# A perceiver layer with routed experts: down weights in 16 KB runs, and the tile that they multiply turned on VectorE

## The chip, the core and the metric

The kernel runs on one core of one Trainium2 chip. The metric is the time on the device, in microseconds (us), of one execution of the whole program; the time given for a kernel is the median of its runs.

## The reference

A layer of three residual blocks works on 256 tokens of 512 numbers, all in float32:

```python
x = x + cross_attention(layernorm(x), ctx)     # ctx: 25088 x 512
x = x + self_attention(layernorm(x))           # 16 heads of 64
x = x + ffn(layernorm(x))

def ffn(x):                                    # H = 512, I = 1024, E = 32
    shared = silu(x @ shared_gate) * (x @ shared_up) @ shared_down
    e = argmax(x @ gate_w)                     # one expert for each token
    xs = x * sigmoid(max(x @ gate_w))
    routed[t] = silu(xs[t] @ gate[e]) * (xs[t] @ up[e]) @ down[e]
    return shared + routed
```

The change is in the last block. Each of the 32 experts has a gate and an up matrix of 512 x 1024 and a down matrix of 1024 x 512, 2 MB each; the shared expert has three of the same sizes.

## The kernel before

The cross attention over the 25088 rows and the self attention come first, and take the time up to about 770 us. Then the tokens are routed. The kernel loads all 32 experts in order, whether tokens chose them or not, and gives each a tile of 32 slots (SLOT = 32). A matmul with a selection matrix, `tokens_to_slots` (L808 to L817), copies the tokens of eight experts at a time into their slots; it reads the token rows with a step of 4 elements (`every_fourth`, L302).

One expert (L839 to L888) goes like this. The 1024 columns of the gate matrix are taken as four blocks of 256 (JG = 4, GW = 256), and each block is multiplied in its own group of 32 columns of TensorE, so the four results lie under each other: row 32j + s of PSUM bank 0 holds slot s and the 256 inner numbers of block j (L846). The up matrix goes the same way into bank 1 (L852). ScalarE makes silu of the first (L1060), VectorE multiplies it by the second into `hh`, 128 x 256 (L1385). The down matmul needs the inner index on the partitions and the slots along the row. So TensorE transposes `hh` in two halves, the even and the odd columns (L865), into bank 2, and ScalarE copies them into `hh_t` (L1065). Eight down matmuls follow (L876), four side by side, and leave four partial sums of 32 slots in bank 3. VectorE copies them into `dd` (L1397), and a matmul with the mask `scat`, which VectorE makes from the slot of each token (L1391), adds them to the rows of the right tokens in banks 4 and 5 (L886).

The order in which the partitions hold the inner index must be the same in `hh_t` and in the down matrix. Before, partition 32j + q holds rows 256j + 2q and 256j + 2q + 1 for each j of 0 to 3: four runs of two rows, 4 KB each, in every partition (L294, L363). The gate and up matrices lie in one run of 16 KB in each partition.

The shared expert is cut into chunks: eight for gate and eight for up (`shared_chunk`, L782), each 128 inner numbers for all 256 tokens, and eight down parts (`shared_down`, L824). Its weights have the same layouts as an expert's, so its chunks pick columns that fit the down layout: a step of 2 elements (L794). Chunks 0 and 1 run before the first expert; the table `shared_work` (L280) puts the others between the steps of experts 0 to 6, one after the up matmuls, one after the transposes, the rest after the down matmuls. Experts 8 to 31 run in loops over a ring of three buffers for each of the three matrices.

Every load is issued by SyncE, on one queue, in an order written out by hand (L402 to L439): before each it waits until TensorE has finished with the buffer (`gate_done`, `up_done`, `down_done`), so a wait holds back all loads behind it. The gate load of expert 9 (L425, issued at L392) waits for the gate matmul of expert 7. In the last expert TensorE runs 48 small warming matmuls ahead of the down matmuls (L870, `keep_warm` at L492) and 20 ahead of the scatter. Each engine runs its instructions in order; ScalarE's `gather` (L1056) fetches the slots of the next expert into `xg` once the transposes, and so the up matmuls, are done with it.

Of the kernel before, what the change touches and what calls it, by code (L numbers as in the profile page):

```python
# [10 lines left out]
ACT = mybir.ActivationFunctionType  # L11
# [56 lines left out]
def perceiver_layer(nc, a):  # L68
    with ExitStack() as ctx:
# [73 lines left out]
        xg = place("xg", [P, HC, SLOT])  # L143
        sg = place("sg", [P, GW])
        hh = place("hh", [P, GW])
        hh_t = place("hh_t", [P, 2, P])
        dd = place("dd", [P, D])
        scat_at = cursor[0]
        scat = place("scat", [P, NQ])
# [90 lines left out]
        y_ready yt_in_psum yt_ready logits_in_psum maxlog_ready token_scale_ready onehot_ready ranks_in_psum  # L240
        sh_gate_in_psum sh_up_in_psum sh_silu_ready sh_h_ready sh_down_done
        gsel_ready gather_in_psum gather_ready slotrep_ready slotrow_in_psum slotrow_ready
        xg_ready gate_done silu_ready up_done h_ready ht_in_psum ht_ready down_done d_ready scat_ready
        scatter_done overflow_known out_ready
        """.split()
        s = {n: ctx.enter_context(nc.semaphore(n)) for n in names}
# [44 lines left out]

        def down_runs(w):

            return w.rearrange("(j p m) n -> p j (m n)", j=JG, m=2)  # L294

        def flat(t):
            return t[:, :, :].rearrange("p c n -> p (c n)")

        def down_flat(t):
            return t[:, :, :].rearrange("p (j m) n -> p j (m n)", m=2)  # L300

        def every_fourth(t, k, c):  # L302

# [4 lines left out]
        def _(sp):  # L308
# [46 lines left out]
            def load_expert(k, g, u, d):  # L355
                sp.dma_start(flat(wg[k]), g).then_inc(gw_loaded[k], 16)
                sp.dma_start(flat(wu[k]), u).then_inc(uw_loaded[k], 16)
                sp.dma_start(down_flat(wd[k]), d).then_inc(dw_loaded[k], 16)

            def expert_weights(e):  # L360
                return (a["r_gate"][bass.ds(e, 1)].rearrange("a (p c) n -> p (a c n)", c=HC),
                        a["r_up"][bass.ds(e, 1)].rearrange("a (p c) n -> p (a c n)", c=HC),
                        a["r_down"][bass.ds(e, 1)].rearrange("a (j p m) n -> p (a j) (m n)", j=JG, m=2))  # L363

            sp.wait_ge(s["c2s_in_psum"], QT)
            load_expert(0, runs(a["s_gate"]), runs(a["s_up"]), down_runs(a["s_down"]))
# [3 lines left out]
            g1, u1, d1 = expert_weights(1)  # L370
            g2, u2, d2 = expert_weights(2)
            sp.wait_ge(s["va_in_psum"], 4)
            sp.dma_start(down_flat(wd[2]), d1).then_inc(dw_loaded[2], 16)
            sp.wait_ge(s["ao_in_psum"], 2)
            sp.dma_start(flat(wg[2]), g1).then_inc(gw_loaded[2], 16)
            sp.dma_start(flat(wu[2]), u1).then_inc(uw_loaded[2], 16)
# [2 lines left out]
            def next_expert(e, k, done):  # L379

                g, u, d = expert_weights(e)
                sp.wait_ge(s["gate_done"], done)
                sp.dma_start(flat(wg[k]), g).then_inc(gw_loaded[k], 16)
                sp.wait_ge(s["up_done"], done)
                sp.dma_start(flat(wu[k]), u).then_inc(uw_loaded[k], 16)
                sp.wait_ge(s["down_done"], done)
                sp.dma_start(down_flat(wd[k]), d).then_inc(dw_loaded[k], 16)


            def gate_of(e, k, done):  # L390
# [6 lines left out]

            def down_of(e, k, done):
                sp.wait_ge(s["down_done"], done)
                sp.dma_start(down_flat(wd[k]), expert_weights(e)[2]).then_inc(dw_loaded[k], 16)  # L400

            gate_of(4, 1, done=1)  # L402
            up_of(2, 1, done=1)
# [17 lines left out]
            sp.wait_ge(s["sh_up_in_psum"], IC)  # L421
            sp.dma_start(flat(wu[0]), expert_weights(8)[1]).then_inc(uw_loaded[0], 16)
            sp.wait_ge(s["sh_down_done"], 1)
            sp.dma_start(down_flat(wd[0]), expert_weights(8)[2]).then_inc(dw_loaded[0], 16)
            gate_of(9, 1, done=8)  # L425
            up_of(9, 1, done=7)
            down_of(9, 1, done=7)
# [16 lines left out]
            with sp.If(more > 0):  # L444
                with sp.Fori(0, OV) as o:
                    e = sp.value_load(eo_i[0:1, bass.ds(o, 1)], min_val=0, max_val=E - 1)
                    sp.wait_ge(s["down_done"], o + E)
                    g_w, u_w, d_w = expert_weights(e)
                    sp.dma_start(flat(wg[0]), g_w).then_inc(gw_loaded[0], 16)
                    sp.dma_start(flat(wu[0]), u_w).then_inc(uw_loaded[0], 16)  # L450
                    sp.dma_start(down_flat(wd[0]), d_w).then_inc(dw_loaded[0], 16)
            for t in range(QT):
                sp.wait_ge(s["out_ready"], t + 1)
                sp.dma_start(a["out"].rearrange("a (t p) d -> p (a t) d", p=P)[:, t, :], x[:, t, :]).then_inc(s["out_stored"], 16)
# [31 lines left out]
        def _(pe):  # L486
# [295 lines left out]
            def shared_chunk(i):  # L782

                gate, o = i < IC, i % IC
                if i == 3:
                    pe.wait_ge(s["slotrow_ready"], 1)
                if i >= 4 and i - 2 < IC:
                    pe.wait_ge(s["sh_silu_ready"], i - 1)
                if i - 2 >= IC:
                    pe.wait_ge(s["sh_h_ready"], i - 1 - IC)  # L790
                if i == IC:
                    pe.wait_ge(uw_loaded[0], 16)
                for c in range(HC):
                    last = mm(ps[:, shared_bank(i), 0:NQ], (wg if gate else wu)[0][:, c, o // 2 * GW + o % 2:(o // 2 + 1) * GW:2], y_t[:, c, :],  # L794
                              start=(c == 0), stop=(c == HC - 1))
                last.then_inc(s["sh_gate_in_psum"] if gate else s["sh_up_in_psum"], 1)

# [41 lines left out]
            def expert(n, gate_w, gate_sem, gate_rnd, k, rnd, first=False, last_one=False, shared=()):  # L839

                pe.wait_ge(s["xg_ready"], n + 1)
                pe.wait_ge(gate_sem, gate_rnd)
                for c in range(HC):
                    for j in range(JG):

                        last = mm(ps[j * SLOT:(j + 1) * SLOT, 0, 0:GW], xg[:, c, :], gate_w[:, c, j * GW:(j + 1) * GW],  # L846
                                  start=(c == 0), stop=(c == HC - 1))
                last.then_inc(s["gate_done"], 1)
                pe.wait_ge(uw_loaded[k], rnd)
                for c in range(HC):  # L850
                    for j in range(JG):
                        last = mm(ps[j * SLOT:(j + 1) * SLOT, 1, 0:GW], xg[:, c, :], wu[k][:, c, j * GW:(j + 1) * GW],  # L852
                                  start=(c == 0), stop=(c == HC - 1))
                last.then_inc(s["up_done"], 1)
                if first:

                    pe.wait_ge(s["slotrep_ready"], 1)
                    for t in range(QT):
                        last = pe.transpose(ps[:, 7, t * P:(t + 1) * P], slot_rep[:, t, :], ident[:, :])
                    last.then_inc(s["slotrow_in_psum"], 1)  # L860
                for kind, i in shared[:1]:
                    shared_part(kind, i)
                pe.wait_ge(s["h_ready"], n + 1)
                for m in range(2):
                    last = pe.transpose(ps[:, 2, m * P:(m + 1) * P], hh[:, m:GW:2], ident[:, :])  # L865
                last.then_inc(s["ht_in_psum"], 1)
                for kind, i in shared[1:2]:
                    shared_part(kind, i)
                if last_one:
                    keep_warm(48, 6)  # L870
                pe.wait_ge(s["ht_ready"], n + 1)
                pe.wait_ge(dw_loaded[k], rnd)
                for m in range(2):
                    for j in range(JG):

                        last = mm(ps[j * SLOT:(j + 1) * SLOT, 3, :], hh_t[:, m, j * SLOT:(j + 1) * SLOT],  # L876
                                  wd[k][:, 2 * j + m, :], start=(m == 0), stop=(m == 1))
                last.then_inc(s["down_done"], 1)
                for kind, i in shared[2:]:
                    shared_part(kind, i)  # L880
                if last_one:
                    keep_warm(20, 6)
                pe.wait_ge(s["d_ready"], n + 1)
                pe.wait_ge(s["scat_ready"], n + 1)
                for t in range(QT):
                    last = mm(ps[:, 4 + t, :], scat[:, t * P:(t + 1) * P], dd[:, :], start=first, stop=True,  # L886
                              skip_group_check=True)
                last.then_inc(s["scatter_done"], 1)  # L888
# [27 lines left out]
        def _(act):  # L916
# [141 lines left out]
            def expert(n, more=True, shared=()):  # L1058
                act.wait_ge(s["gate_done"], n + 1)
                act.activation(sg[:, :], ps[:, 0, 0:GW], ACT.Silu).then_inc(s["silu_ready"], 1)  # L1060
                for kind, i in shared[:1]:
                    if kind == "mid" and i < IC:
                        shared_silu(i)
                act.wait_ge(s["ht_in_psum"], n + 1)
                act.activation(hh_t[:, :, :].rearrange("p m n -> p (m n)"), ps[:, 2, 0:2 * P], ACT.Copy).then_inc(s["ht_ready"], 1)  # L1065
                if more:

                    gather(n + 1)
                for kind, i in shared[1:]:
                    if kind == "mid" and i < IC:  # L1070
                        shared_silu(i)
# [26 lines left out]
        def _(dve):  # L1098
# [283 lines left out]
            def expert(n, first=False, shared=()):  # L1382
                dve.wait_ge(s["silu_ready"], n + 1)
                dve.wait_ge(s["up_done"], n + 1)
                dve.tensor_tensor(hh[:, :], sg[:, :], ps[:, 1, 0:GW], ALU.mult).then_inc(s["h_ready"], 1)  # L1385
                if first:
                    dve.wait_ge(s["slotrow_in_psum"], 1)
                    dve.tensor_copy(slot_row[:, :], ps[:, 7, 0:NQ]).then_inc(s["slotrow_ready"], 1)
# [83 lines left out]
```

## Time and profile before

| | us |
|---|---|
| median of 3 runs | 1248.23 |
| lowest, highest run | 1245.89, 1248.48 |
| profiled execution, its own time | 1245.71 |
| its span, first to last instruction | 1243.8 |

Over the whole span TensorE is busy 1112.1 us (89%), VectorE 579.0, ScalarE 392.5, GpSimd 3.5. In a profile, PE is TensorE's matmuls, PEld its weight loads, DVE VectorE, ACT ScalarE, SP SyncE; L876 is line 876 of the kernel. PEclk is the clock that TensorE was granted, as a share of full speed. A form such as 128x256 is partitions x elements. One float32 matmul of the program shows as two records.

### The profile page before, as it was taken

To read this page: it belongs to the slowest core of one execution; us is meant where nothing else is said; L and a number is where in the kernel's file an instruction comes from. 1 tells how busy PE (TensorE), PEld (TensorE's weight loads), DVE (VectorE), ACT (ScalarE), POOL (GpSimd) and SP (SyncE) were. 2 spreads that over 40 slices of the span, in tenths; PEclk is the share of its full clock that TensorE was granted. 3 is DMA by queue.
4 is the path that set the end of the run, shared out by engine and by line. 5 is a ranking of instruction groups with operands and counts; after the bars stand their busy time and mean duration, and the time that the engine had idled before them with its cause. 6 is when DMAs were issued, how large, how long until landed. Compare 5 with 4: busy or idle time off the path is not lost.

```text
span 1243.8 us, 17657 instructions
## 1 busy us (share of the span) xinstructions
PE 1112.1 (89%) x7048; PEld 783.3 (63%) x7048; DVE 579.0 (47%) x955; ACT 392.5 (32%) x645; POOL 3.5 (0%) x20
## 2 busy tenths in 40 slices
PE   8999999999999999999999989999886556666666
PEld 8768888888888888888887846655532222222223
DVE  2367777777777777787754155311111000100001
ACT  1245545545545555555432144101110000000000
POOL 1000000000000000000000000000000000000000
PEclk9999999999999999999999999999998999888899
DMA  9258454554554554544606513899999999999996
GB/s 353 81 200 340 169 202 156 181 198 148 193 187 152 200 176 162 202 161 176 205 32 253 221 68 151 338 420 422 401 420 424 423 422 422 422 422 422 422 420 281
DMA packets 84783, 331.11 MB, mean 266 GB/s; under 512 B 3600, under 2 KB 3728, under 8 KB 75408
## 3 DMA queue, kind: packets, MB, share of 16 engines
q1 hardware_dynamic: 84752, 330.66, 68.3%
q8 instruction: 24, 0.39, 0.1%
q14 instruction: 7, 0.06, 0.0%
HBM read 330.12 MB, written 0.52 MB: 266 GB/s over the span
## 4 chain that ended last, share of the span: by engine, by line
PE 73%; SPq 16%; DMA 8%; DVE 2%; ACT 1%; issue 1%; DVEq 0%
SPq L392 11%; PE ps L537 7%; PE ps L538 7%; PE ps L558 7%; PE ps L539 7%; PE ps L560 7%; PE ps L559 7%; DMA wu<-in_r_up 5%; PE ps L546 3%; SPq L396 3%; DMA wd<-in_r_down 3%; PE ps L794 2%; PE ps L852 2%; PE ps L876 2%; PE ps L886 2%; PE ps L846 2%
## 5 line engine op out<-in xcount | busy, mean ns | idle before, releaser
L537 PE MATMUL ps<-ctt_hi,q_hi 128*128 128x512 f32 x392 | 156.9, 400 | 0.9 <-DVE gate L1220 0.9
L538 PE MATMUL ps<-ctt_lo,q_hi 128*128 128x512 f32 x392 | 152.8, 390 | 0.0
L539 PE MATMUL ps<-ctt_hi,q_lo 128*128 128x512 f32 x392 | 152.7, 390 | 0.0
L560 PE MATMUL ps<-nat_hi,pt_lo 128*128 128x512 f32 x392 | 152.7, 389 | 0.0
L558 PE MATMUL ps<-nat_hi,pt_hi 128*128 128x512 f32 x392 | 152.6, 389 | 0.1
L559 PE MATMUL ps<-nat_lo,pt_hi 128*128 128x512 f32 x392 | 152.5, 389 | 0.0
L1385 DVE TENSOR_TENSOR hh<-sg,ps 128x256 f32<-128x256 f32 x32 | 13.5, 421 | 247.6 <-PE ps L852 247.6
L1130 DVE TENSOR_TENSOR nat_lo<-nat,nat_hi 128x2048 fp32r<-128x2048 f32 x49 | 112.3, 2293 | 24.4 <-ACT nat_hi L930 24.4
L876 PE MATMUL ps<-wd,hh_t 128*32 128x512 f32 x512 | 78.9, 744 | 40.7 <-DMA wd<-in_r_down 38.3
L1125 DVE TENSOR_TENSOR ctt_lo<-ctt,ctt_hi 128x2048 fp32r<-128x2048 f32 x49 | 111.9, 2284 | 0.0
L940 ACT ACTIVATE pexp<-ps,st 128x512 f32<-128x512 f32 x98 | 66.6, 686 | 138.4 <-DVE st L1146 138.4
L1152 DVE SCALAR_TENSOR_TENSOR acc<-acc,st,ps 128x512 f32<-128x512 f32 x98 | 68.9, 745 | 70.3 <-PE ps L560 70.3
L852 PE MATMUL ps<-wu,xg 128*32 128x256 f32 x1024 | 64.7, 395 | 38.8 <-DMA wu<-in_r_up 38.8
L934 ACT ACTIVATE pt_hi<-ps 128x1024 fp32r<-128x1024 f32 x49 | 50.3, 1027 | 138.9 <-PE ps L546 138.9
L930 ACT ACTIVATE nat_hi<-nat 128x2048 fp32r<-128x2048 f32 x49 | 93.5, 1908 | 0.0
L926 ACT ACTIVATE ctt_hi<-ctt 128x2048 fp32r<-128x2048 f32 x49 | 93.4, 1906 | 0.0
L1060 ACT ACTIVATE sg<-ps 128x256 f32<-128x256 f32 x32 | 12.3, 384 | 246.0 <-PE ps L846 246.0
L1397 DVE COPY dd<-ps 128x512 f32<-128x512 f32 x32 | 22.1, 692 | 141.8 <-PE ps L876 141.8
L886 PE MATMUL ps<-dd,scat 128*128 128x512 f32 x128 | 68.1, 657 | 19.3 <-DVE dd L1397 19.3
L558 PEld LDWEIGHTS ps<-nat_hi,pt_hi 128*128 128x128 f32 x392 | 73.6, 188 | 15.4 <-issue 0.2
L539 PEld LDWEIGHTS ps<-ctt_hi,q_lo 128*128 128x128 f32 x392 | 73.6, 188 | 15.4
L560 PEld LDWEIGHTS ps<-nat_hi,pt_lo 128*128 128x128 f32 x392 | 73.6, 188 | 15.3
(252 smaller groups left out, 1364.2 us busy)
## 6 DMA issues: line engine op xcount, KB each, us to landing
wu<-in_r_up SPq DMA_DIRECT2D x32, 2048.0 KB, 30.2
wd<-in_r_down SPq DMA_DIRECT2D x32, 2048.0 KB, 33.9
wg<-in_r_gate SPq DMA_DIRECT2D x31, 2048.0 KB, 36.1
ctt<-in_ctx_t SPq DMA_DIRECT2D x49, 1024.0 KB, 5.1
nat<-in_ctx_rows SPq DMA_DIRECT2D x49, 1024.0 KB, 7.3
w_gate<-in_w_g_t SPq DMA_DIRECT2D x2, 1024.0 KB, 11.5
w_k<-in_w_k SPq DMA_DIRECT2D x1, 2048.0 KB, 14.0
w_v<-in_w_v SPq DMA_DIRECT2D x1, 2048.0 KB, 11.8
```

The source lines that it names most:

```text
L392: sp.dma_start(flat(wg[k]), expert_weights(e)[0]).then_inc(gw_loaded[k], 16)
L537: mm(o, qh, ctt_hi[par][:, c, :], start=(c == 0), stop=False)
L538: mm(o, qh, ctt_lo[par][:, c, :], start=False, stop=False)
L539: last = mm(o, ql, ctt_hi[par][:, c, :], start=False, stop=(c == HC - 1))
L558: mm(o, pt_hi[:, q, t, :], nat_hi[par][:, t, :], start=(t == 0), stop=False)
L559: mm(o, pt_hi[:, q, t, :], nat_lo[par][:, t, :], start=False, stop=False)
L560: last = mm(o, pt_lo[:, q, t, :], nat_hi[par][:, t, :], start=False, stop=(t == KT - 1))
L876: last = mm(ps[j * SLOT:(j + 1) * SLOT, 3, :], hh_t[:, m, j * SLOT:(j + 1) * SLOT], wd[k][:, 2 * j + m, :], start=(m == 0), stop=(m == 1))
L926: act.activation(ctt_hi[par][:, :, :], ctt[par][:, :, :], ACT.Copy).then_inc(s["ctt_hi_ready"], 1)
L930: act.activation(nat_hi[par][:, :, :], nat[par][:, :, :], ACT.Copy).then_inc(s["nat_hi_ready"], 1)
L1125: dve.tensor_tensor(ctt_lo[par][:, :, :], ctt[par][:, :, :], ctt_hi[par][:, :, :].bitcast(F32), ALU.subtract).then_inc(s["ctt_lo_ready"], 1)
L1130: dve.tensor_tensor(nat_lo[par][:, :, :], nat[par][:, :, :], nat_hi[par][:, :, :].bitcast(F32), ALU.subtract).then_inc(s["nat_lo_ready"], 1)
```

## The change

The down matrix is laid with eight rows in each partition, p*8 to p*8 + 7: one run of 16 KB (L294 and L363; the loads write the whole tile, `flat` in place of `down_flat`). For this, `hh_t` becomes 128 x 8 x 32: partition 32j + i, group m and slot s hold the inner number 256j + 8i + m. This is what a transpose of 32 x 32 blocks of `hh` gives when its columns are read in steps of 8, and VectorE's transpose does that straight from `hh`, after waiting for its own product. TensorE's two transposes, ScalarE's copy and their semaphore go; ScalarE waits for the up matmuls before it gathers the next slots. Eight down matmuls remain, one for each m, in the four column groups in turn. The shared expert's chunks read their gate and up weights with a step of 8 instead of 2.

```diff
-        hh_t = place("hh_t", [P, 2, P])
+        hh_t = place("hh_t", [P, IC, SLOT])
...
-            return w.rearrange("(j p m) n -> p j (m n)", j=JG, m=2)
+            return w.rearrange("(p m) n -> p (m n)", m=IC)
...
-                sp.dma_start(down_flat(wd[k]), d).then_inc(dw_loaded[k], 16)
+                sp.dma_start(flat(wd[k]), d).then_inc(dw_loaded[k], 16)
...
-                        a["r_down"][bass.ds(e, 1)].rearrange("a (j p m) n -> p (a j) (m n)", j=JG, m=2))
+                        a["r_down"][bass.ds(e, 1)].rearrange("a (p m) n -> p (a m n)", m=IC))
...
-                    last = mm(ps[:, shared_bank(i), 0:NQ], (wg if gate else wu)[0][:, c, o // 2 * GW + o % 2:(o // 2 + 1) * GW:2], y_t[:, c, :],
+                    last = mm(ps[:, shared_bank(i), 0:NQ], (wg if gate else wu)[0][:, c, o:FI:IC], y_t[:, c, :],
...
-                pe.wait_ge(s["h_ready"], n + 1)
-                for m in range(2):
-                    last = pe.transpose(ps[:, 2, m * P:(m + 1) * P], hh[:, m:GW:2], ident[:, :])
-                last.then_inc(s["ht_in_psum"], 1)
...
-                for m in range(2):
-                    for j in range(JG):
-
-                        last = mm(ps[j * SLOT:(j + 1) * SLOT, 3, :], hh_t[:, m, j * SLOT:(j + 1) * SLOT],
-                                  wd[k][:, 2 * j + m, :], start=(m == 0), stop=(m == 1))
+                for m in range(IC):
+                    j = m % JG
+                    last = mm(ps[j * SLOT:(j + 1) * SLOT, 3, :], hh_t[:, m, :], wd[k][:, m, :],
+                              start=(m < JG), stop=(m >= IC - JG))
...
-                act.wait_ge(s["ht_in_psum"], n + 1)
-                act.activation(hh_t[:, :, :].rearrange("p m n -> p (m n)"), ps[:, 2, 0:2 * P], ACT.Copy).then_inc(s["ht_ready"], 1)
                 if more:
 
+                    act.wait_ge(s["up_done"], n + 1)
                     gather(n + 1)
...
                 dve.tensor_tensor(hh[:, :], sg[:, :], ps[:, 1, 0:GW], ALU.mult).then_inc(s["h_ready"], 1)
+                dve.wait_ge(s["h_ready"], n + 1)
+                dve.transpose(hh_t[:, :, :], hh[:, :].rearrange("p (i m) -> p m i", m=IC)).then_inc(s["ht_ready"], 1)
```

## Rows read from the trace of the kernel before

**Rows 1.** Stretches: start:end, length, busy us (x instructions), PEclk, DMA share, GB/s.

```profile
785.85:887.05 101.20, 100.25 (x788) 58.73 (x784) 15.45 (x36) 11.92 (x35) 0.00 (x0) 1.00 1.00 412
...
921.58:1229.39 307.81, 198.75 (x1805) 75.84 (x1794) 28.92 (x63) 20.54 (x64) 0.00 (x0) 0.89 1.01 421
1229.39:1243.80 14.41, 9.97 (x122) 6.12 (x122) 2.66 (x5) 0.39 (x1) 0.00 (x0) 1.00 0.32 124
```

**Rows 2.** Timeline, TensorE: start, us, what, [idle before it <- releaser].

```profile
990.71 1.93 PE L852 MATMUL ps<-wu,xg 128*32 128x256 f32 x32 [1.65 <-DMA wu<-in_r_up]
...
995.87 1.92 PE L876 MATMUL ps<-wd,hh_t 128*32 128x512 f32 x16 [2.11 <-DMA wd<-in_r_down]
...
1005.60 3.34 PE L852 MATMUL ps<-wu,xg 128*32 128x256 f32 x32 [2.90 <-DMA wu<-in_r_up]
...
1229.39 1.93 PE L852 MATMUL ps<-wu,xg 128*32 128x256 f32 x32 [1.89 <-DMA wu<-in_r_up]
```

**Rows 3.** Transfers, 1094 to 1097 us (4 KB packets), then 1100 to 1107 (16 KB).

```profile
DMA packets 298, 1.21 MB, mean 404 GB/s; under 512 B 2, under 2 KB 2, under 8 KB 298
...
q1 hardware_dynamic: 298, 1.21, 101.1%
...
DMA packets 200, 3.01 MB, mean 431 GB/s; under 512 B 16, under 2 KB 16, under 8 KB 16
...
q1 hardware_dynamic: 200, 3.01, 101.3%
```

**Rows 4.** Stretches: one of gate and up loads (16 KB packets) alone.

```profile
966.00:972.50 6.50, 5.56 (x52) 2.11 (x52) 0.69 (x1) 0.00 (x0) 0.00 (x0) 1.00 1.00 426
```

**Rows 5.** Chain that ended last: start us, us, what; two shared chunks, a gather.

```profile
800.69 1.93 PE ps L794 x8
802.85 1.74 PE ps L794 x8
...
880.88 3.73 PE ps L815 x16
```

**Rows 6.** Weight loads by line: ns min/median/max; step 2, 4 and 1.

```profile
L794 PEld LDWEIGHTS ps<-y_t,wg x64: 194/197/205, 773.3 to 807.8; 128*128 128x128 f32 x64
...
L815 PEld LDWEIGHTS ps<-gsel,y x64: 307/329/329, 778.9 to 898.1; 128*128 128x128 f32 x64
...
L828 PEld LDWEIGHTS ps<-wd,h_t x32: 186/190/197, 845.3 to 878.1; 128*128 128x128 f32 x32
```

**Rows 7.** Timeline, SyncE's queue: two load issues (down of 8, gate of 9).

```profile
879.19 0.38 SPq L424 DMA_DIRECT2D wd<-in_r_down  x1
887.05 0.33 SPq L392 DMA_DIRECT2D wg<-in_r_gate  x1
```

**Rows 8.** Issues at 879.19 and 887.05: count, size, us to landing.

```profile
wd<-in_r_down SPq DMA_DIRECT2D x1, 2048.0 KB, 10.7
...
wg<-in_r_gate SPq DMA_DIRECT2D x1, 2048.0 KB, 7.7
```

**Rows 9.** Stretches: the 1.3 us around the issue at 887.05.

```profile
886.90:888.20 1.30, 1.30 (x32) 0.79 (x28) 0.00 (x0) 0.38 (x1) 0.00 (x0) 1.00 1.01 303
```

**Rows 10.** Timeline, all engines, the last expert's tail.

```profile
1231.46 0.42 DVE L1385 TENSOR_TENSOR hh<-sg,ps 128x256 f32<-128x256 f32 x1 [7.87 <-PE ps L852]
1231.80 0.35 DVE L1391 TENSOR_SCALAR scat<-slot_row,slot_tab 128x256 f32<-128x256 f32 x1
1231.94 0.51 PE L865 MATMUL ps<-ident,hh 128*128 128x128 f32 x2 [0.61 <-DVE hh L1385]
...
1232.28 2.84 PE L492 MATMUL ps<-identb 128*128 128x128 bf16 x48
1232.48 0.39 ACT L1065 ACTIVATE hh_t<-ps 128x256 f32<-128x256 f32 x1 [4.53 <-PE ps L865]
1235.05 1.92 PE L876 MATMUL ps<-wd,hh_t 128*32 128x512 f32 x16
...
1237.05 0.69 DVE L1397 COPY dd<-ps 128x512 f32<-128x512 f32 x1 [4.90 <-PE ps L876]
```

More of the change, by code:

```diff
@@ L242, in perceiver_layer @@
         gsel_ready gather_in_psum gather_ready slotrep_ready slotrow_in_psum slotrow_ready
-        xg_ready gate_done silu_ready up_done h_ready ht_in_psum ht_ready down_done d_ready scat_ready
+        xg_ready gate_done silu_ready up_done h_ready ht_ready down_done d_ready scat_ready
         scatter_done overflow_known out_ready
@@ L292, in down_runs @@
         def down_runs(w):
-            return w.rearrange("(j p m) n -> p j (m n)", j=JG, m=2)
+            return w.rearrange("(p m) n -> p (m n)", m=IC)
         def flat(t):
             return t[:, :, :].rearrange("p c n -> p (c n)")
-        def down_flat(t):
-            return t[:, :, :].rearrange("p (j m) n -> p j (m n)", m=2)
         def every_fourth(t, k, c):
@@ L372, in _ @@
             sp.wait_ge(s["va_in_psum"], 4)
-            sp.dma_start(down_flat(wd[2]), d1).then_inc(dw_loaded[2], 16)
+            sp.dma_start(flat(wd[2]), d1).then_inc(dw_loaded[2], 16)
             sp.wait_ge(s["ao_in_psum"], 2)
@@ L386, in next_expert @@
                 sp.wait_ge(s["down_done"], done)
-                sp.dma_start(down_flat(wd[k]), d).then_inc(dw_loaded[k], 16)
+                sp.dma_start(flat(wd[k]), d).then_inc(dw_loaded[k], 16)
             def gate_of(e, k, done):
@@ L399, in down_of @@
                 sp.wait_ge(s["down_done"], done)
-                sp.dma_start(down_flat(wd[k]), expert_weights(e)[2]).then_inc(dw_loaded[k], 16)
+                sp.dma_start(flat(wd[k]), expert_weights(e)[2]).then_inc(dw_loaded[k], 16)
             gate_of(4, 1, done=1)
@@ L423, in _ @@
             sp.wait_ge(s["sh_down_done"], 1)
-            sp.dma_start(down_flat(wd[0]), expert_weights(8)[2]).then_inc(dw_loaded[0], 16)
+            sp.dma_start(flat(wd[0]), expert_weights(8)[2]).then_inc(dw_loaded[0], 16)
             gate_of(9, 1, done=8)
@@ L450, in _ @@
                     sp.dma_start(flat(wu[0]), u_w).then_inc(uw_loaded[0], 16)
-                    sp.dma_start(down_flat(wd[0]), d_w).then_inc(dw_loaded[0], 16)
+                    sp.dma_start(flat(wd[0]), d_w).then_inc(dw_loaded[0], 16)
             for t in range(QT):
```

## The prediction, made before the changed kernel ran

> **What bounds the kernel now.** I first cut the expert stage into stretches and read each one's busy times and transfer rate. From 785.85 to 887.05 us TensorE is busy 100.25 of 101.20 us, while transfers run at 412 GB/s: both are full. From 921.58 to 1229.39 us TensorE is busy 198.75 of 307.81 us and the transfers stay at 421 GB/s: here the transfers alone set the time. The last 14.41 us move 124 GB/s and are a serial tail [rows 1]. TensorE's own order in the third stretch says the same: up and down matmuls each sit idle until a load lands [rows 2]. The up matmul starts at 990.71 and, 16 experts on, at 1229.39 [rows 2]: 238.68 / 16 = 14.918 us an expert, the time of three loads of 2 MB. So an edit pays there only if it makes a load shorter; TensorE's and ScalarE's time saved in that stretch becomes a longer wait.
>
> **Change 1, the down load in 16 KB runs.** Gate and up loads have 16 KB runs already, 128 packets each or 8 per DMA engine; the down load has 512 packets of 4 KB, 32 per engine. In three microseconds with nothing but 4 KB packets, 296 of them (298 less two semaphore writes) took 101.1% of 16 engines: 3000 x 16 x 1.011 / 296 = 164 ns each, 32 x 164 = 5.25 us a load. In seven microseconds of 16 KB packets, 184 (200 less 16) took 101.3%: 617 ns each, 8 x 617 = 4.93 us a load [rows 3]. The upper end of the gain is thus 0.31 us an expert. But 2 x 4.93 + 5.25 = 15.11 us is more than the 14.918 that an expert takes, since packets overlap a little where sizes change. The measured period gives the lower end: 14.918 - 3 x 4.93 = 0.12 us. By rate, a load at 426 GB/s takes 2.097 MB / 426 = 4.92 us [rows 4], and 14.918 - 3 x 4.92 = 0.16. I take 0.18, near the ends that rest on the period, since it counts everything. The up load that releases the last expert has 22 down loads (experts 9 to 30) before it in the stretch that only transfers bound: 22 x 0.18 = 4.0 us, with ends of 2.6 and 6.8.
>
> The Trainium skill's page "DMA: Bandwidth & Descriptors", section "Why small descriptors are slow (HBM only)", gives a packet a fixed extra of about three 32-byte bus beats: 4 KB would cost 131 beats and 16 KB 515, so a down load would shrink by 1.7%. As an estimate from that page alone this is 0.09 us a load and 1.9 us in all; the packet rows show 6%, the period over 2%.
>
> **Change 2, TensorE's stretch.** Until 887.05 SyncE waits for TensorE: there the gate load of expert 9 is issued, when the gate matmul of expert 7 ends, and the transfers' rate has just sunk to 303 GB/s [rows 7, 9]. So this moment limits what the shorter loads before it can give.
> It moves by two things. TensorE loses its two transposes: between two shared chunks they cost the 0.23 us from 802.62, where one chunk ends (800.69 + 1.93), to 802.85, where the next begins [rows 5]. Seven experts (0 to 6) lie before 887.05: -1.6 us.
> Against it stands an edit that looks like bookkeeping: the shared gate and up weights are now loaded into TensorE with a step of 8 elements instead of 2. Loads of 128x128 with step 1 take 190 ns, with step 2, 197 ns, both under the 256-column matmul (1.74 us for 8, 217 ns each); with step 4 (the token gather, L815) they take 329 ns and the sixteen take 3.73 us, 233 ns each [rows 5, 6]. Step 8 is not in the trace. Its ends are no loss (217 ns) and another doubling of the step's price, 2 x 233 = 466 ns. I take the nearest row, 233: 16 ns x 8 = 0.13 us a chunk, and 14 chunks (2 to 15) lie after the first request at 785.85: +1.8 us. The two chunks ahead of it would cost 0.3 us more at most; selection of tokens runs beside them.
> The Trainium skill's "SBUF — State Buffer", section "Door 1: The DMA port swizzle", speaks against the new step: reads keep full rate only while two or more fall in one 16-byte line, so four fp32 and more apart each access pays. By that rule steps 4 and 8 pay alike and 233 ns stands; no row here shows step 8.
> The request therefore moves by +0.2 us. The slowest DMA engine, however, was not idle at all: its down load of expert 8 landed at 879.19 + 10.7 = 889.9 and the next gate load at 887.05 + 7.7 = 894.75 [rows 7, 8], 4.9 us apart, a load's own time. It gains 7 x 0.18 = 1.3 us from the shorter loads (experts 2 to 8), until it too meets the gap. I take 0.8 us, with ends of 1.3 and, at 466 ns, a loss of 26 (below).
>
> **Change 3, the turn itself.** From the product's end to the down matmuls takes about 1.0 us where nothing lies between: transposes 0.51, copy 0.39 and handovers of 0.06 like the one from product to transposes. VectorE's transpose of 128x256 is not in the trace; its ends are a 128x256 pass from SBUF, 0.35 us, and twice that, as the 128x512 copy takes 0.69 [rows 10]. I take 0.45. It delays the scatter mask behind it by as much, and nobody waits for that until the down product has been copied. In the shared experts it is covered by two chunks (3.7 us), in the stretch that transfers bound by the wait for the down load, some 3 us after the up matmuls. Without that cover it would still be shorter than 1.0. ScalarE's gather of the next tokens moves ahead to the end of the up matmuls and is as well hidden. The down matmuls stay eight of the same shape, four column groups side by side. The gain here is 0 in both stretches.
>
> **The tail.** The last up load releases TensorE at 1229.39. Up matmuls, product (to 1231.88), transposes, 48 warming matmuls (1232.28 to 1235.1) and only then the down matmuls, 5.66 us after 1229.39 [rows 2, 10]. The last down load lands about 5.1 us after the up load (14.918 - 2 x 4.92), so warming and transposes hold the matmuls up, not the load. Afterwards warming starts with the end of the up matmuls at +2.0 and ends at about +4.8; the load lands at +4.9 and becomes the late one. 5.66 - 4.95 = 0.7 us gained; ends 0 and 0.9.
>
> **The sum.** 4.0 + 0.8 + 0.7 = 5.5 us. The profiled execution, 1245.71 us (span 1243.8 and 1.9 around it), becomes 1240.2. It is 2.5 us under the median of the runs, 1248.23; against that median the forecast is 1242.7 us.
>
> **Rivals.**
> A. *The transfers pay no less for 16 KB.* The 0.12 to 0.31 us would belong to the change of sizes or to the memory behind it. For: packets overlap, so their lengths overstate the gain. Against: the rate is 404 GB/s in 4 KB packets and 426 in 16 KB, on the same queue, ten microseconds apart [rows 3, 4]. Then only the tail and some tenths are left: about 1247. By the estimate from the Trainium skill's page on descriptors the time would be 1244.8, inside the forecast's own range.
> B. *TensorE's clock in the tail.* The clock falls to half in the third stretch (mean 0.89), and an up matmul group then takes 3.34 instead of 1.93 us; the tail ran at 1.00 [rows 1, 2]. Without transposes TensorE waits about 3 us in one piece after each up group, so half clock may come oftener. Over 30 experts the transfers hide it; in the tail it can cost 1.4 for up, 2.8 for warming (part of it under the load) and the like: some 5 us, time about 1247.7. Against: the gate group still comes right ahead, and the same waits were there before.
> C. *Step 8 loads become the bound* (the other side). Place: the 14 shared chunks before 887.05. Price at 466 ns: 14 x 8 x (466 - 217) = 28 us, less 1.6; the transfers run dry, as SyncE issues only when TensorE frees a buffer. Minus 4.7 of gains: 1248.23 + 21.7 = 1270. It decides from where the added time eats 4.7 + 1.3 + 1.6 = 7.6 us: 7600 / 112 = 68 ns over 217, 285 ns a load. For: step 4 costs where step 2 does not. Against: TensorE's transposes read with step 2 and the gather with 4 and both keep near the matmul's pace.
> D. *The better end*: 0.31 us a load, step 8 free: 6.8 + 1.3 + 0.8 = 8.9 us, 1239.3.
>
> **How the numbers follow.** Forecast (gain of 3 to 7.5 us) 0.55, D 0.10, A 0.13, B 0.12, C and smaller losses of its kind 0.10. A difference under 0.2% (2.5 us) can't be told from none. Faster is the forecast, D and half of B: 0.71; same is A and most of the rest of B: 0.19; slower is C: 0.10. The range runs from D's 1239.0 to 1248.0, past A and B; the likeliest case's own is 1240.5 to 1245.5.
>
> **What would show it.** Up matmuls 14.74 us apart after 930 us, and 16 KB packets alone; the shared chunks' eight in about 1.87 us and loads of step 8 near 233 to 329 ns; the gate load of expert 9 issued within a microsecond of 887; VectorE's transpose under 0.7 us; the last down matmuls starting when the load lands, about 5 us after the up load. A period of 14.9, chunks over 2.3 us, or a tail at half clock would make it wrong.

## The result and the profile after

The changed kernel takes 1244.29 us (median of 10 runs, 1241.27 to 1245.73), the kernel before 1246.78 (10 runs, 1244.97 to 1248.48). The ratio is 0.9976, 95% interval 0.9965 to 0.9987: faster by 0.24%, some 3 us (the medians differ by 2.5), where 5.5 were forecast. The profiled execution took 1241.81 us, span 1239.9; before it was 1245.71, span 1243.8. The spans differ by 3.9 us, more than the medians do, because a single execution carries luck of about 1 us. Of the 3.9, 0.48 arise ahead of the expert stage (its first request comes at 785.37 instead of 785.85): TensorE ran 3.4 us at half clock near 725 us in the execution of before and not in this one.

The page, parts 1 and 2, of the kernel after:

```profile
PE 1099.4 (89%) x6984; PEld 779.0 (63%) x6984; DVE 598.4 (48%) x987; ACT 383.6 (31%) x613; POOL 3.5 (0%) x20
...
DMA packets 72111, 331.11 MB, mean 267 GB/s; under 512 B 3600, under 2 KB 3728, under 8 KB 58512
```

TensorE does 12.7 us less than before and ScalarE 8.9 less, VectorE 19.4 more: the turn has moved as meant. Of the packets under 8 KB, 16896 are gone, 33 loads of 512. Busy time that moved by over 10 us and a time that moved by 3 do not belong together: hardly any of it was on the path. The stretches of the expert stage come next (columns as in [rows 1]). The cuts at 785.37, 888.49 and 1226.17 are the same events as 785.85, 887.05 and 1229.39 there; the cut at 924.22 lies later within expert 10 than 921.58 did, so of that stretch only the rate is compared:

```profile
785.37:888.49 103.12, 102.17 (x774) 63.05 (x770) 19.75 (x43) 10.02 (x28) 0.00 (x0) 1.00 0.98 408
...
924.22:1226.17 301.95, 185.56 (x1733) 68.11 (x1733) 41.21 (x83) 14.26 (x41) 0.00 (x0) 0.90 1.01 428
1226.17:1239.90 13.73, 9.64 (x120) 5.87 (x120) 3.28 (x6) 0.00 (x0) 0.00 (x0) 1.00 0.31 121
```

The reader is to see three different signs. The stretch up to the request of expert 9's gate load has become 1.92 us longer (101.20 before). The stretch that transfers bound moves 428 GB/s instead of 421. The tail is 0.68 us shorter (14.41 before). From the request of expert 9's gate load to the last up matmuls, after (first fence) and before (second):

```profile
888.49:1226.17 337.68, 213.51 (x2033) 82.04 (x2025) 49.93 (x106) 18.57 (x53) 0.00 (x0) 0.91 1.00 425
```

```profile
887.05:1229.39 342.34, 226.68 (x2080) 90.06 (x2072) 35.40 (x82) 25.22 (x77) 0.00 (x0) 0.91 1.01 420
```

This is 4.66 us less. The up matmuls of two experts, 16 apart, from TensorE's timeline (columns as in [rows 2]):

```profile
990.82 1.93 PE L849 MATMUL ps<-wu,xg 128*32 128x256 f32 x32 [1.58 <-DMA wu<-in_r_up]
...
1226.17 1.93 PE L849 MATMUL ps<-wu,xg 128*32 128x256 f32 x32 [1.49 <-DMA wu<-in_r_up]
```

235.35 / 16 = 14.709 us an expert against 14.918: 0.209 us less, 4.6 us over the 22 experts of the forecast, as the stretch above says. The chain in TensorE's stretch (start, us, what) is to be laid beside [rows 5], and the weight loads of the shared chunks beside [rows 6]. The chain:

```profile
800.73 4.14 PE ps L791 x16
...
806.73 2.22 PE ps L791 x8
```

Their weight loads by line, ns min/median/max:

```profile
L791 PEld LDWEIGHTS ps<-y_t,wg x64: 312/337/338, 772.5 to 808.3; 128*128 128x128 f32 x64
```

Two chunks now run without a pause, but take 4.14 us. Before they took 1.93 and 1.74 with 0.23 of transposes between, 3.90 in all. So the transposes' 0.23 is gained and 0.47 lost. The third chunk takes 2.22 us instead of 1.93. The loads, with a step of 8, take 337 ns instead of 197. At the end of the stretch, SyncE's two issues, from its timeline (beside [rows 7]):

```profile
880.62 0.33 SPq L421 DMA_DIRECT2D wd<-in_r_down  x1
888.49 0.33 SPq L389 DMA_DIRECT2D wg<-in_r_gate  x1
```

These two issues in the view of the transfers, last the us to landing (beside [rows 8]):

```profile
wd<-in_r_down SPq DMA_DIRECT2D x1, 2048.0 KB, 7.6
...
wg<-in_r_gate SPq DMA_DIRECT2D x1, 2048.0 KB, 7.6
```

And the 2.3 us around the second issue, with the rate at the end of the line (beside [rows 9]):

```profile
887.50:889.80 2.30, 2.30 (x52) 1.31 (x43) 0.00 (x0) 0.38 (x1) 0.00 (x0) 1.00 0.53 93
```

Both loads land 7.6 us after their issue, no longer than the first request's load, which met an idle queue (7.8 us in this kernel), and between them the transfers fall to 93 GB/s. TensorE paces the loads here. In the tail, the warming matmuls and the down matmuls (beside [rows 10]):

```profile
1228.04 2.85 PE L489 MATMUL ps<-identb 128*128 128x128 bf16 x48
...
1231.15 1.92 PE L868 MATMUL ps<-wd,hh_t 128*32 128x512 f32 x16 [0.26 <-DMA wd<-in_r_down]
```

The down matmuls start 4.98 us after the up matmuls instead of 5.66, and it is their load that they wait for last.

### The profile page after: what moved, and what is told of

Its sections match the earlier page's. It is cut to its first block, busy times and chain, and to the rows that moved or that the text cites. A ratio compares the mean times of both kernels' runs of the same rounds, so it can differ in the third digit from the quotient of the medians.

```text
span 1239.9 us, 17529 instructions
## 1 busy us (share of the span) xinstructions
PE 1099.4 (89%) x6984; PEld 779.0 (63%) x6984; DVE 598.4 (48%) x987; ACT 383.6 (31%) x613; POOL 3.5 (0%) x20
## 4 chain that ended last, share of the span: by engine, by line
PE 73%; DMA 24%; DVE 2%; ACT 1%; issue 0%; SPq 0%; DVEq 0%
DMA wd<-in_r_down 23%; PE ps L534 7%; PE ps L535 7%; PE ps L555 7%; PE ps L557 7%; PE ps L536 7%; PE ps L556 7%; PE ps L543 3%; PE ps L868 3%; PE ps L791 3%; PE ps L509 2%; PE ps L522 2%; PE ps L843 2%; PE ps L878 2%; PE ps L849 2%; PE ps L812 1%
## 5 line engine op out<-in xcount | busy, mean ns | idle before, releaser
L556 PEld LDWEIGHTS ps<-nat_lo,pt_hi 128*128 128x128 f32 x392 | 73.6, 188 | 15.3
```

The lines of the kernel that those rows point to most:

```text
L556: mm(o, pt_hi[:, q, t, :], nat_lo[par][:, t, :], start=False, stop=False)
```

## The experiments

Theory: the shorter loads give 0.2 us an expert where transfers alone bind, the tail gives 0.7, and TensorE's stretch loses by the step of 8, through the one request at its end. The rivals were that VectorE's turn delays that stretch, and that the shorter loads only empty the queue sooner. Four kernels tell the parts apart. The main measure beside the time is TensorE's stretch: from the first load that SyncE requests there (gate of expert 4, after the gate matmul of expert 0) to the request of expert 9's gate.

**The change without the step of 8.** The shared expert alone keeps the old down layout (in it partition q, 0 to 127, holds rows 256j + 2q and 256j + 2q + 1 for each j, not partition 32j + q as the description of the kernel before says):

```diff
-            return w.rearrange("(p m) n -> p (m n)", m=IC)
+            return w.rearrange("(j p m) n -> p j (m n)", j=JG, m=2)
...
-                sp.dma_start(flat(wd[k]), d).then_inc(dw_loaded[k], 16)
+                sp.dma_start(down_flat(wd[k]) if old else flat(wd[k]), d).then_inc(dw_loaded[k], 16)
...
-                    last = mm(ps[:, shared_bank(i), 0:NQ], (wg if gate else wu)[0][:, c, o:FI:IC], y_t[:, c, :],
+                    last = mm(ps[:, shared_bank(i), 0:NQ], (wg if gate else wu)[0][:, c, o // 2 * GW + o % 2:(o // 2 + 1) * GW:2], y_t[:, c, :],
```

> The changed kernel, but the shared expert keeps its old down layout and so its step of 2 in the gate and up chunks; the routed experts and the turn are as changed. Theory (the step of 8 costs TensorE's stretch, and the gate load of expert 9 waits for it): two chunks take 3.67 us instead of 4.14 and the third 1.93 instead of 2.22; from the first load request to that of expert 9's gate 99.6 us instead of 103.12, and the queue is only just empty then; about 3 us faster than the changed kernel, 5.5 us faster than the kernel before (ratio 0.9955). Rival 1 (VectorE's turn or the moved waits delay the stretch): chunks stay above 2.0 us, ratio 0.998 as with the whole change. Rival 2 (the shorter loads only empty the queue sooner): the request comes earlier but the loads behind it do not, ratio 0.998.

Measured: 1239.30 us against 1246.00, ratio 0.9945 (0.9933 to 0.9958). It is the forecast's size and more. Two chunks in its chain:

```profile
800.51 3.66 PE ps L794 x16
```

The first request of TensorE's stretch and that of expert 9's gate, in SyncE's timeline:

```profile
785.91 0.33 SPq L392 DMA_DIRECT2D wg<-in_r_gate  x1
...
885.48 0.33 SPq L392 DMA_DIRECT2D wg<-in_r_gate  x1
```

The stretch is 885.48 - 785.91 = 99.57 us, to the tenth what the theory said. Both rivals fall: VectorE's turn is in this kernel and delays nothing, and the loads behind the earlier request come earlier too (the table below).

**The loads alone.** The kernel before with 16 KB runs; the down rows then meet the wrong inner numbers.

```diff
-                        a["r_down"][bass.ds(e, 1)].rearrange("a (j p m) n -> p (a j) (m n)", j=JG, m=2))
+                        a["r_down"][bass.ds(e, 1)].rearrange("a (p m) n -> p (a m n)", m=IC))
...
-                sp.dma_start(down_flat(wd[k]), d).then_inc(dw_loaded[k], 16)
+                sp.dma_start(flat(wd[k]), d).then_inc(dw_loaded[k], 16)
```

> The kernel before with the down loads in 16 KB runs alone; the transposes, the copy and the step of 2 stay, so the down rows meet the wrong inner numbers and the output is another one. Theory: 0.21 us less for each expert, 4.6 us from expert 9 on, and 7 x 0.21 = 1.5 us ahead of the request at 887 since the slowest DMA engine had no idle time there; nothing in the tail, where the warming matmuls hold the down product; 6 us faster (0.995). Rival (what the loads gain before 887 is lost in waiting for TensorE): 4.6 us (0.9963). Rival A of the prediction: nothing.

Measured: 1242.27 against 1246.00, ratio 0.9967 (0.9954 to 0.9979), 4.1 us. The interval, 2.6 to 5.7 us, takes in the rival's 4.6 and ends just short of the theory's 6; the trace decides. The same two requests:

```profile
786.11 0.33 SPq L392 DMA_DIRECT2D wg<-in_r_gate  x1
...
887.31 0.33 SPq L392 DMA_DIRECT2D wg<-in_r_gate  x1
```

The second one's landing:

```profile
wg<-in_r_gate SPq DMA_DIRECT2D x1, 2048.0 KB, 7.8
```

The stretch is 101.20 us as before, and the load lands 7.8 us after its request, as before (7.7). The first request, issued to an idle queue, landed after 8.3 us in the kernel before. The shorter loads ahead of the second gave nothing: the rival was right. The down load of expert 8 does land 8.9 us after its issue instead of 10.7, but the gate load behind it lands no sooner. In the kernel before, too, that load had found its queue all but empty (303 GB/s, [rows 9]); that it landed a load's length after the one before it, which the prediction read as a queue without a gap, was chance.

**The turn alone.** The kernel before with VectorE's transpose, loads and step as they were; the tile does not fit the layout.

```diff
-                pe.wait_ge(s["h_ready"], n + 1)
-                for m in range(2):
-                    last = pe.transpose(ps[:, 2, m * P:(m + 1) * P], hh[:, m:GW:2], ident[:, :])
-                last.then_inc(s["ht_in_psum"], 1)
...
+                dve.wait_ge(s["h_ready"], n + 1)
+                dve.transpose(hh_t[:, :, :].rearrange("p a (b i) -> p (a b) i", i=SLOT), hh[:, :].rearrange("p (i m) -> p m i", m=IC)).then_inc(s["ht_ready"], 1)
```

> The kernel before with the turn on VectorE alone (transposes, copy and their semaphore gone, the gather of the next slots released by the up matmuls); loads and the step of 2 stay, so the turned tile does not fit the down layout and the output is another one. Theory: TensorE's stretch is 1.6 us shorter but the slowest DMA engine has no idle time to give back there; the tail 0.5 to 0.7 us shorter: ratio 0.9995. Rival (TensorE's time paces the loads): 1.6 + 0.6 = 2.2 us, 0.9982. Rival (VectorE's turn delays the stretch): slower than before.

Measured: 1246.12 against 1246.00, ratio 1.0001 (0.9991 to 1.0011): the theory's 0.9995 lies inside, 2.2 us does not. The two requests:

```profile
787.34 0.33 SPq L392 DMA_DIRECT2D wg<-in_r_gate  x1
886.91 0.33 SPq L392 DMA_DIRECT2D wg<-in_r_gate  x1
```

The second one's landing:

```profile
wg<-in_r_gate SPq DMA_DIRECT2D x1, 2048.0 KB, 9.0
```

The request comes 1.63 us earlier in the stretch (99.57), but its load takes 9.0 us: with 4 KB packets the queue is not yet empty, so for this load 1.3 of the 1.6 us become waiting in the queue. Later loads show more of the gain. The up matmuls of expert 28 before (first fence), and those of experts 28 and 31 with the turn alone, with the warming and down matmuls behind the last:

```profile
1184.66 1.93 PE L852 MATMUL ps<-wu,xg 128*32 128x256 f32 x32 [1.20 <-DMA wu<-in_r_up]
```

```profile
1184.43 1.93 PE L852 MATMUL ps<-wu,xg 128*32 128x256 f32 x32 [1.55 <-DMA wu<-in_r_up]
...
1230.72 3.64 PE L852 MATMUL ps<-wu,xg 128*32 128x256 f32 x32 [3.28 <-DMA wu<-in_r_up]
1234.29 3.80 PE L492 MATMUL ps<-identb 128*128 128x128 bf16 x48
1238.02 1.92 PE L872 MATMUL ps<-wd,hh_t 128*32 128x512 f32 x16
```

Counted from the first request, those of expert 28 start at 397.09 us instead of 398.81. These 1.72 us are what the first rival says, TensorE's time pacing the loads, and they come without the shorter loads. Then two up loads come late, and the last up matmuls start at 443.38, 0.16 less than before; behind them half clock takes the 0.7 us of the tail and more (3.64 us for up, 3.80 for warming). Why the median of eleven runs shows no gain one trace can't say. The granted clock of these runs, 0.955 to 0.963 of full speed, lies under that of every run of the kernel before beside them (0.967 to 0.981): half clock was more frequent, but where it fell in the other runs is not shown.

**The step alone.** The kernel before, with the chunks reading other columns.

```diff
-                    last = mm(ps[:, shared_bank(i), 0:NQ], (wg if gate else wu)[0][:, c, o // 2 * GW + o % 2:(o // 2 + 1) * GW:2], y_t[:, c, :],
+                    last = mm(ps[:, shared_bank(i), 0:NQ], (wg if gate else wu)[0][:, c, o:FI:IC], y_t[:, c, :],
```

> The kernel before with the step of 8 alone in the shared gate and up chunks, which so pick other columns than the shared down rows expect (another output). Theory: 14 chunks by 0.27 us = 3.8 us later at the request of expert 9's gate, of which the slowest DMA engine's backlog hides 1.5: 2.3 us slower (1.0018). Rival (the queue hides it all): no difference. Rival (all of it reaches the end): 3.8 us, 1.003.

Measured: 1250.24 against 1246.00, ratio 1.0034 (1.0021 to 1.0048): 4.2 us slower, the last rival's figure. No backlog hides anything. Two chunks and the transposes in its chain:

```profile
802.91 2.22 PE ps L794 x8
805.12 0.23 PE ps L865 x2
805.35 2.01 PE ps L794 x8
```

The two requests:

```profile
787.23 0.33 SPq L392 DMA_DIRECT2D wg<-in_r_gate  x1
...
892.35 0.33 SPq L392 DMA_DIRECT2D wg<-in_r_gate  x1
```

The stretch is 105.12 us, 3.92 longer. Put together from the six traces; the last two columns count the start of the up matmuls of experts 28 and 31 from the first request, in brackets against before:

| kernel | stretch, us | against before | gate load lands after | up of expert 28 | up of expert 31 |
|---|---|---|---|---|---|
| before | 101.20 | | 7.7 | 398.81 | 443.54 |
| loads alone | 101.20 | 0.00 | 7.8 | 394.96 (-3.85) | 439.09 (-4.45) |
| turn alone | 99.57 | -1.63 | 9.0 | 397.09 (-1.72) | 443.38 (-0.16) |
| step alone | 105.12 | +3.92 | 7.8 | 402.86 (+4.05) | 447.61 (+4.07) |
| whole change | 103.12 | +1.92 | 7.6 | 396.67 (-2.14) | 440.80 (-2.74) |
| change without the step | 99.57 | -1.63 | 8.3 | 392.97 (-5.84) | 437.27 (-6.27) |

Turn and step add up to +2.29, the whole to +1.92: between two chunks without transposes one weight load less stands in the open. Up to expert 28 the parts nearly add: loads and turn alone make -5.57, the change without the step -5.84; with the step they make -1.52, the whole change -2.14. Each value is of one execution, and in the turn alone two late loads moved the last column by 1.56 us.

**The whole change with another order of requests.** If the step costs only through that one request, loads that could go ahead of it should hide it.

```diff
-            gate_of(9, 1, done=8)
             up_of(9, 1, done=7)
             down_of(9, 1, done=7)
+            gate_of(9, 1, done=8)
```

> The whole changed kernel; only SyncE's order is another: the up and down loads of expert 9, whose buffers are free earlier, are issued ahead of its gate load, so the queue has two loads in it while SyncE waits for the gate matmul of expert 7. Theory (the step of 8 costs only through that one request, which finds the queue empty): loads follow each other without a gap after the down load of expert 8, some 3 us less than the whole change, about 6 us faster than the kernel before (0.9952), although the chunks stay at 4.14 and 2.22 us. Rival (TensorE's longer stretch reaches the end another way): as the whole change, 0.9976.

Measured: 1240.68 against 1245.36, ratio 0.9961 (0.9947 to 0.9974). The whole change's 0.9976 lies outside. By the time this is about 2 us better than the whole change, and the theory's 3 (0.9952) lies inside the interval; in the trace the last up matmuls start 1225.45 - 787.78 = 437.67 us after the first request, 3.1 less than in the whole change (440.80). Two issues in the view of the transfers, last the us to landing:

```profile
wd<-in_r_down SPq DMA_DIRECT2D x1, 2048.0 KB, 7.7
...
wu<-in_r_up SPq DMA_DIRECT2D x1, 2048.0 KB, 13.1
```

The first row is the down load of expert 8, issued at 883.00, the second the up load of expert 9, issued at 883.37. That second load now waits behind the first, so the gap ahead of expert 9's loads is closed. But the first lands after 7.7 us: it, too, found an empty queue. It waits for the shared down parts, the step of 8 had delayed it as well, and the theory had named only one of the two requests.

**The same order with the old shared layout.**

> The changed kernel with the shared expert's old down layout (step of 2) and the up and down loads of expert 9 ahead of its gate load. Theory: with the step of 2 the gap at that request was only 0.8 us, so 0.8 us less than the same kernel in the old order: ratio 0.994. Rival (the request paces more than the trace shows): 2 us less, 0.993.

Measured: 1239.68 against 1245.36, ratio 0.9945 (0.9932 to 0.9958). Beside the same kernel in the old order (0.9945 in its own comparison) the 0.8 us can't be told; in the traces the third load of expert 9 lands 116.86 us after the first request instead of 118.09. The rival's 0.993 lies just outside the interval; the 1.23 us of the trace lie between the theory's 0.8 and the rival's 2, nearer the theory.

**The turn twice.** The whole change with a second transpose behind the first.

```diff
-                dve.transpose(hh_t[:, :, :], hh[:, :].rearrange("p (i m) -> p m i", m=IC)).then_inc(s["ht_ready"], 1)
+                dve.transpose(hh_t[:, :, :], hh[:, :].rearrange("p (i m) -> p m i", m=IC)).then_inc(s["dve_step2"], 1)
+                dve.wait_ge(s["dve_step2"], n + 1)
+                dve.transpose(hh_t[:, :, :], hh[:, :].rearrange("p (i m) -> p m i", m=IC)).then_inc(s["ht_ready"], 1)
```

> The whole changed kernel with VectorE's transpose done twice, one after the other, 0.65 us more for each expert. Theory (the turn is hidden: behind two chunks, behind the wait for the down load, in the tail behind the warming matmuls): no difference to the whole change, 0.998. Rival (the turn is on the path): 0.65 us in the tail and in the experts 7 to 10, up to 3 us, then equal to the kernel before.

Measured: 1244.41 against 1245.36, ratio 0.9984 (0.9975 to 0.9993): the whole change's 0.9976 lies inside. From its tail (columns as in [rows 10]):

```profile
1232.02 2.85 PE L489 MATMUL ps<-identb 128*128 128x128 bf16 x48
1232.23 0.42 DVE L1376 TENSOR_TENSOR hh<-sg,ps 128x256 f32<-128x256 f32 x1 [8.13 <-PE ps L849]
1232.68 0.65 DVE L1378 STREAM_TRANSPOSE hh_t<-hh 128x256 f32<-128x256 f32 x1
1233.36 0.64 DVE L1380 STREAM_TRANSPOSE hh_t<-hh 128x256 f32<-128x256 f32 x1
...
1234.80 1.93 PE L868 MATMUL ps<-wd,hh_t 128*32 128x512 f32 x16
```

Even two turns end at 1234.00, before the warming matmuls do. Here the price of the turn is hidden with room for another.

**What a step costs.** The whole change with other steps in the chunks, for its profile alone.

```diff
+                step = 8 if i < 2 else (1, 3, 4, 16, 32)[(i - 2) // 3]
                 for c in range(HC):
-                    last = mm(ps[:, shared_bank(i), 0:NQ], (wg if gate else wu)[0][:, c, o:FI:IC], y_t[:, c, :],
+                    first = 0 if step > 8 else c * FI
+                    last = mm(ps[:, shared_bank(i), 0:NQ], flat((wg if gate else wu)[0])[:, first:first + P * step:step], y_t[:, c, :],
```

> The changed kernel with other steps in the shared chunks (other columns, so another output): chunks 2 to 4 step 1, 5 to 7 step 3, 8 to 10 step 4, 11 to 13 step 16, 14 and 15 step 32; 0 and 1 stay at 8. By the rule of 16-byte lines (the Trainium skill, SBUF - State Buffer) steps of 4 and more cost alike: loads of about 330 ns, 240 ns a matmul, and steps 1 and 3 near 190 to 200 ns, 217 a matmul. Rival (the cost grows with the step): 16 and 32 above 260 ns a matmul.

From its timeline (one run, 1243.44 us), two chunks each with steps 1, 3, 4, 16 and 32:

```profile
790.07 3.62 PE L793 MATMUL ps<-y_t,wg 128*128 128x256 f32 x16
...
802.70 3.79 PE L793 MATMUL ps<-y_t,wg 128*128 128x256 f32 x16
...
815.57 4.11 PE L793 MATMUL ps<-y_t,wu 128*128 128x256 f32 x16
...
828.95 3.93 PE L793 MATMUL ps<-y_t,wu 128*128 128x256 f32 x16
...
842.05 3.94 PE L793 MATMUL ps<-y_t,wu 128*128 128x256 f32 x16
```

Steps 16 and 32 cost no more than 4, even a little less, and step 8 (4.21 us for the same pair in the whole change's timeline) is the dearest. So the price does not grow with the step beyond 4 to 8, and the second doubling to 466 ns that the prediction kept as an end does not exist. The Trainium skill's "SBUF — State Buffer", section "Door 1: The DMA port swizzle", says that an access which crosses to a new 16-byte line pays a penalty; the trace agrees, as loads with elements 16 bytes (four elements) or more apart are all dearer, and at 16 and 32 elements no dearer than at 4. The weight loads of this run by line, ns min/median/max:

```profile
L793 PEld LDWEIGHTS ps<-y_t,wg x64: 186/251/338, 775.3 to 809.7; 128*128 128x128 f32 x64
...
L793 PEld LDWEIGHTS ps<-y_t,wu x64: 291/309/333, 815.6 to 845.4; 128*128 128x128 f32 x64
```

Of the 64 gate loads 24 have step 1, 24 step 3 and 16 step 8, so the median, 251 ns, is a load of step 3: longer than the 190 of step 1, where the expectation had 190 to 200. It still hides behind the matmuls: a chunk of step 3 takes 2.06 us, one of step 1 1.99. The price rises over steps 3 and 4 and does not jump at 4. In the up row 24 loads have step 4 and 40 have steps 16 and 32, so its median, 309, is one of these.

**Warming against half clock.** The kernel with the old shared layout and the reordered loads, with warming matmuls in the last two experts:

```diff
+                if warm:
+                    keep_warm(24, 6)
                 pe.wait_ge(uw_loaded[k], rnd)
...
+                elif warm:
+                    keep_warm(36, 6)
```

> The kernel with the old shared layout and the reordered loads of expert 9, and beside it small warming matmuls in the last two experts, where TensorE waits for the up load (24) and for the down load (36). Theory (rival B at its right size): half clock in the last up matmuls costs 1.4 us in a part of the runs; with warming the last up matmuls always take 1.93 us, from the last up load to the end takes 13.8 to 14.0 us, and the median falls by 0.4 to 0.8 us (ratio 0.994). Rival (the clock does not depend on what TensorE did just before): the same tails and median as without.

Measured: 1239.02 against 1246.57, ratio 0.9938 (0.9925 to 0.9950); without warming 0.9945. A gain of 0.4 to 0.8 us can't be told at this width. What a tail at half clock costs is in the trace of the loads alone (first fence: up matmuls at half clock, after 2.88 us of waiting), against the warmed kernel (second fence):

```profile
1225.20 3.40 PE L852 MATMUL ps<-wu,xg 128*32 128x256 f32 x32 [2.88 <-DMA wu<-in_r_up]
```

```profile
1220.79 1.51 PE L492 MATMUL ps<-identb 128*128 128x128 bf16 x24
1223.73 1.93 PE L854 MATMUL ps<-wu,xg 128*32 128x256 f32 x32 [1.43 <-DMA wu<-in_r_up]
```

Half clock in the last up matmuls costs 1.5 us here; the 48 warming matmuls behind them are at full clock again (2.84 us, as before). In the turn alone half clock lasted into the warming (3.80 us), and the down matmuls started 7.30 us after the up matmuls, 2.3 later than the 4.98 of the whole change. That warming prevents this is not shown: the same kernel without it had its last up matmuls at 1.93 us too in its one trace.

**Warming at the start of the self attention too.**

```diff
+            keep_warm(24, 5)
             for c in range(AC):
                 if c + 1 < AC:
                     pair_scores(c + 1)
+                if c == 0:
+                    keep_warm(14, 5)
```

> The kernel of the run before with 24 and 14 more warming matmuls where the self attention starts and TensorE waits for its first heads (near 725 us). Theory (part of the spread between runs is half clock at that place): no half clock near 725, the first request of the expert stage at 785 to 786 us instead of up to 788, the median 1 to 2 us lower (ratio 0.9925) and a smaller spread. Rival (the spread before the expert stage has another cause): the median as without, or 0.5 us higher for the warming itself.

Measured: 1238.97 against 1246.57, ratio 0.9943 (0.9929 to 0.9956): no lower. In the profiled execution no half clock is left near 725 us and the first request comes at 785.66, where the kernel without it had 6.8 us of half clock there and came to it at 786.96. But over six runs neither the median nor the spread (1237.44 to 1241.14) is smaller. How much of the spread between runs that place holds stays open.

The best versions are the four of the changed kernel in which the shared chunks keep the step of 2, 1238.97 to 1239.68 us, 0.55 to 0.62% under the kernel before; between them these runs can't tell.

## Why the prediction was right or wrong

- **Sign and mechanism of change 1: right; its term a little small.** 4.0 us were forecast, 0.209 x 22 = 4.6 came. The value 0.18 was drawn towards the period's end of the bounds, 0.12 to 0.31; the truth lay nearer the middle. Rival A, no gain by size, fell with the period of 14.709; the loads alone have it too (the last two up matmuls start 14.70 us apart), the step alone keeps 14.92. The prediction's estimate from the Trainium skill's "DMA: Bandwidth & Descriptors", section "Why small descriptors are slow (HBM only)", was 1.9 us for this term; the trace shows over twice that. That the time it gave, 1244.8, comes within 0.5 us of the 1244.29 measured is chance: a larger gain and a loss elsewhere made it up.
- **TensorE's stretch: this step failed.** A gain of 0.8 us was forecast, a loss of 1.9 came. Two terms of it were wrong. The step of 8 was priced at 0.13 us a chunk from the gather's pace of 233 ns; it costs 0.24 in a pair and 0.29 alone, since the matmuls start 240 ns apart and the first load of each run, 0.12 us longer, stands in the open where TensorE came from other work. Per expert this is 0.76 instead of 0.39 us, and 3.9 us with that step alone instead of 1.8. And the 1.3 us that the shorter loads before the request were to give are 0.0: the request found a queue all but empty. The row had shown it: 303 GB/s at that moment, and a landing 7.7 us after issue, no longer than the 8.3 of the first request into an idle queue. So the request came 1.92 us later, not within the microsecond that the prediction named as its sign, and the chunks took 2.07 to 2.22 us instead of 1.87.
- **The turn: hidden, as said.** It takes 0.64 us, not 0.45, and doubling it changes nothing that can be measured. In experts 7 to 10, where nothing covers it, the down matmuls start 0.72 us after the product's end, against 1.02 with transposes and copy.
- **The tail: 0.7 forecast, 0.68 in the trace.** The load has become the late one: the down matmuls start after a wait of 0.26 us for it.
- **Rival B: real, at less than half its price.** Half clock in the tail cost 1.5 us in the trace of the loads alone and 2.3 in that of the turn alone, not 5. It was not the cause of the missing part: the tail of the changed kernel ran at 1.00.
- **Rival C: the right place, a far smaller price.** Loads of step 8 did become the bound of the chunks, at 240 ns, under the 285 from which they would have turned the sign. Rival D had neither its 0.31 us a load nor a free step.
- **The sum.** 4.6 + 0.7 - 1.9 = 3.4 us, less what chunks 0 and 1 lose ahead of that stretch (up to 2 x 0.24), against 3.0 by the ratio. The time came nearer the forecast than the gain did by luck: 1242.7 was counted from 1248.23, the median of three runs of the kernel before, and ten runs put that kernel at 1246.78. Without the step of 8 the same change gives 6.7 to 6.9 us.

## What to carry to other kernels

An edit of a layout is paid for where its other readers are: here the column step in an untouched stage took back half of what the layout gained, and giving that one reader its old layout returned it. Before a saving is counted in a stage that two resources fill, look for the request at which one waits for the other; a landing time that equals an empty queue's says that the loads before it have nothing to give. Follow each part to the end of its trace before adding parts: here they nearly added over twenty experts, and the time of the turn alone still showed nothing of its share.

## What the runs showed of the hardware

- A transfer in 4 KB packets took 5.11 us for 2 MB between 16 KB ones (14.918 less two of 4.90, a third of 14.709), 0.21 us longer than in 16 KB packets.
- TensorE's float32 weight loads of 128x128 took 190 ns with a step of 1 element, 197 with 2, 251 with 3, 329 with 4 and 337 with 8. Steps of 16 and 32 cost less than 8: 309 ns, and 3.93 us for two chunks against 4.21.
- TensorE's matmuls of 256 columns started 216 ns apart with weights of step 2, 233 with 4, 240 with 8.
- VectorE's transpose of 128x256 float32 took 0.634 us, nearly twice a plain pass of that shape (0.35).
